# Four chained graph layers with the adjacency in SBUF tiles: tiles of later slabs loaded and used between the row pieces, and the hyperbolic chain run for four slabs at once

### What does this kernel compute?

```python
h = jnp.maximum(_layernorm(x), 0.0); x = x + _L0_gnn_ref(h, adj, W0, b0)
h = jnp.maximum(_layernorm(x), 0.0); x = x + _L1_gnn_ref(h, adj, W1, b1)
h = jnp.maximum(_layernorm(x), 0.0); x = x + _L2_gnn_ref(h, adj, W2, b2)
h = jnp.maximum(_layernorm(x), 0.0); x = x + _L3_gnn_ref(h, adj, W3)

def _L0_gnn_ref(input, adj, W, b):
    A = adj + eye
    D = 1.0 / sqrt(sum(A, axis=1))          # needs all of a row of adj
    return relu((A * D[:, None] * D[None, :]) @ (input @ W) + b)

def _L1_gnn_ref(x, adj, weight, bias):
    h = proj(mobius_matvec(weight, x)); h = proj(mobius_add(h, proj(expmap0(bias))))
    h = proj(expmap0(adj @ logmap0(h)))      # tanh, log and norms of every row
    xt = relu(logmap0(h)); return proj(expmap0(xt))
# L2: the normalized adjacency again, without relu; L3: relu(adj @ (X @ W))
```

### What does the change do?

In the upward sweep, phase r takes, beside column r-1 of slabs r-1 to r+2, all earlier columns of slab r+2. Tiles of up to three slabs below are so loaded between the pieces of row r and multiplied before slab r itself is complete. The row sums of three slabs are open at once, so a third bank (`o_ps`) is used for them. Six slabs in place of four keep a partial sum in SBUF and are finished later. The order of the tiles that close the slabs is changed, the first `hyp` chain runs for the slabs 4 to 7 together (16 columns wide) in place of two chains of 8, and the assumed durations of the scheduler are changed. Number and kind of tiles, products and loads stay.

```diff
-HELD = 4
+HELD = 6
+AHEAD = 2
+SUM_BANKS = AHEAD + 1
+
+def phase(r):
+    far = min(r + AHEAD, SLABS)
+    early = [(far, c) for c in range(r - 1)] if far < SLABS else []
+    return early + [(r - 1, r - 1)] + [(i, r - 1) for i in range(r, min(far, LAST) + 1)]
+
+def first_loads():
+    steps = [("tile", 0, 0)] + [("piece", 0, k) for k in range(LAST)]
+    for r in range(1, SLABS):
+        tiles = [("tile", i, c) for i, c in phase(r) if i != c]
+        own = [("piece", r, k) for k in range(LAST - r)]
+        row = []
+        while own or tiles:
+            if own:
+                row.append(own.pop(0))
+            if tiles:
+                row.append(tiles.pop(0))
+        row.insert(max(0, len(row) - 2), ("tile", r, r))
+        steps += row
+    return steps
...
-    for i in range(SLABS):
-        for c in range(i - 1):
-            add(i, c, first(i), sums=True)
-        if i:
-            add(i - 1, i - 1, first(i - 1))
-            add(i, i - 1, first(i), sums=True)
-    for i, c in [(5, 6), (4, 5), (4, 6), (7, 7), (6, 7), (5, 7), (4, 7)]:
+    for r in range(1, SLABS):
+        for i, c in phase(r):
+            add(i, c, first(i), sums=i != c)
+    for i, c in [(4, 5), (3, 4), (3, 5), (7, 7), (6, 7), (5, 6), (5, 7), (4, 6), (4, 7), (3, 6), (3, 7)]:
         add(i, c, (0, "end"))
-    for i in (3, 2):
-        for c in range(LAST, i, -1):
-            add(i, c, (0, "end"))
+    for c in range(LAST, 2, -1):
+        add(2, c, (0, "end"))
...
-GROUPS = [(6, 2), (4, 2), (2, 2), (0, 2)]
+GROUPS = [(4, 4), (2, 2), (0, 2)]
+WIDE = TILES * max(width for _, width in GROUPS)
...
-US = dict(hi=1.02, lo=1.2, stats0=2.1, ln0=2.0, h0=1.64, rows=2.1, eye=3.3, row_sum=0.9, deg=1.1, deg1=0.2, dpow=1.5, part=0.6,
-          sum=0.7, hT=0.6, times_w=2.1, m=2.1, dot=0.2, turn_h=1.2, hyp1=0.2, hyp1pow=1.7, hypm=0.2, hypmpow=1.7, hyp2=1.9, logs=0.4,
+US = dict(hi=1.02, lo=1.2, stats0=1.5, ln0=1.3, h0=1.64, rows=2.1, eye=1.8, row_sum=0.9, deg=1.0, deg1=0.2, dpow=1.5, part=0.6,
+          sum=0.7, hT=0.6, times_w=1.1, m=2.1, dot=0.2, turn_h=0.7, hyp1=0.2, hyp1pow=1.7, hypm=0.2, hypmpow=1.7, hyp2=1.9, logs=0.4,
           hyp3=1.5, htanh=1.5, hyp4=3.5, hyp4pow=1.7, logs_sum=1.7, hyp5=1.4, mul=1.3, bias=1.2, relu=2.8, postpow=2.0, post=1.2,
-          tanh=1.5, stats=2.1, ln=2.2, h=1.7, send=0.1, turn=2.1, x=2.1, s_hi=0.65, s_lo=0.7)
+          tanh=1.5, stats=1.5, ln=1.8, h=1.7, send=0.1, turn=1.2, x=1.9, s_hi=0.65, s_lo=0.7)
...
-            if sums and i >= 2:
-                after.append(("row_sum", i - 2))
+            if sums and i > SUM_BANKS and g == SUMMED[i][0]:
+                after.append(("row_sum", i - SUM_BANKS))
...
-        row_ps = [m_ps[:, b, :] for b in range(2)]
+        row_ps = [m_ps[:, 0, :], m_ps[:, 1, :], o_ps[:].rearrange("p t f -> p (t f)")]
...
+                if p == 0:
+                    pe.wait_ge(rows_summed, LAST)
```

More of the change, by code:

```diff
@@ L118, in tile_at @@
     return next(g for g, t in enumerate(TILE_ORDER) if t[:2] == (i, c) and layer in [j for j, _ in t[2]])
+SUMMED = [[g for g, t in enumerate(TILE_ORDER) if t[0] == i and t[3]] for i in range(SLABS)]
 def piece_segments(i):
@@ L141, in load_order @@
 def load_order():
[L143 to L155, removed]
+    loads = [("tile", tile_at(i, c, 0)) if step == "tile" else ("piece", i, c) for step, i, c in first_loads()]
     done = {n for n in loads}
@@ L308, in plan @@
             step("PE", 0, ("turn", layer, i), ("sum", layer, i), *([("x", *before_n)] if n and layer == 0 else []),
-                 *([("x", *two_back)] if two_back and layer else []), us=0.9 if layer == 1 else 2.1)
+                 *([("x", *two_back)] if two_back and layer else []), us=0.8 if layer == 1 else 1.2)
             if layer == 1:
@@ L314, in plan @@
                 step("ACT", 0, ("tanh", 1, i), ("post", 1, i))
-            step("DVE", 0, ("x", layer, i), ("tanh" if layer == 1 else "turn", layer, i), us=0.7 if layer == 3 else 2.1)
+            step("DVE", 0, ("x", layer, i), ("tanh" if layer == 1 else "turn", layer, i), us=0.7 if layer == 3 else 1.9)
             if layer == 3:
@@ L463, in build @@
         minus_half = sb("minus_half", [P, TILES])
-        half = sb("half", [P, 2, 2 * TILES])
+        half = sb("half", [P, 2, WIDE])
         stats = sb("stats", [P, TILES, 6])
@@ L472, in build @@
         ln_bias = sb("ln_bias", [P, SLABS, TILES])
[L473 to L478, removed]
+        junk_a, junk_v = o_sb[0][:, 0:F], o_sb[1][:, 0:F]
+        sq = sb("sq", [P, 2, 2, WIDE])
+        nrm = sb("nrm", [P, 2, WIDE])
+        dots = sb("dots", [P, 2, WIDE])
+        hyp = sb("hyp", [P, 28, WIDE])
         bstat = sb("bstat", [P, 16])
@@ L636, in _ @@
             act.wait_ge(consts_landed, 48)
-            nc.scalar.activation(junk_a[:], bias[:, 1, :], ACT.Square, accum_out=bstat[:, 0:1]).then_inc(bias_step, 1)
+            nc.scalar.activation(junk_a, bias[:, 1, :], ACT.Square, accum_out=bstat[:, 0:1]).then_inc(bias_step, 1)
             act.wait_ge(bias_step, 3)
@@ L897, in hyper @@
                     b = stt(V(27), V(13), 2.0, V(19), ALU.mult, ALU.add, need=b)
-                    a = tt(V(28), V(22), V(5), ALU.mult, need=a)
-                    b = tt(V(29), V(27), V(15), ALU.mult, need=b)
-                    a = tt(V(30), V(29), V(28), ALU.add, need=b)
+                    a = tt(V(26), V(22), V(5), ALU.mult, need=a)
+                    b = tt(V(3), V(27), V(15), ALU.mult, need=b)
+                    a = tt(V(6), V(3), V(26), ALU.add, need=b)
                     needs(a)
-                    nc.vector.tensor_scalar(V(17), V(30), TINY2, None, ALU.max).then_inc(hyp_to_pool, 1)
+                    nc.vector.tensor_scalar(V(17), V(6), TINY2, None, ALU.max).then_inc(hyp_to_pool, 1)
                     dve.wait_ge(hyp_to_pool, 3 * q + 3)
@@ L941, in _ @@
             dve.wait_ge(consts_landed, 48)
-            nc.vector.scalar_tensor_tensor(junk_v[:], hyp_b[:, 0, :], 1.0, hyp_b[:, 0, :], ALU.mult, ALU.mult,
+            nc.vector.scalar_tensor_tensor(junk_v, hyp_b[:, 0, :], 1.0, hyp_b[:, 0, :], ALU.mult, ALU.mult,
                                            accum_out=bstat[:, 8:9]).then_inc(bias_step, 1)
@@ L945, in _ @@
             dve.wait_ge(bias_step, 8)
-            nc.vector.scalar_tensor_tensor(junk_v[:], w[:, 1, :], 1.0, hyp_b[:, 0, :], ALU.mult, ALU.mult,
+            nc.vector.scalar_tensor_tensor(junk_v, w[:, 1, :], 1.0, hyp_b[:, 0, :], ALU.mult, ALU.mult,
                                            accum_out=w1x[:, F:F + 1]).then_inc(wb_ready, 1)
@@ L949, in _ @@
             dve.wait_ge(bias_step, 9)
+            dve.wait_ge(wb_ready, 1)
             for step in PLAN["DVE"]:
@@ L976, in _ @@
                         dve.wait_ge(rows_added, i + 1)
-                        dve.wait_ge(unit_used, 2 * tile_at(i, i - 1, 0) + 2)
-                        nc.vector.tensor_tensor(row_part[:], row_part[:], row_ps[i % 2], ALU.add).then_inc(rows_summed, 1)
+                        dve.wait_ge(unit_used, 2 * SUMMED[i][-1] + 2)
+                        nc.vector.tensor_tensor(row_part[:], row_part[:], row_ps[i % SUM_BANKS], ALU.add).then_inc(rows_summed, 1)
                     if i < LAST:
@@ L1053, in unit @@
                 if sums:
-                    if c == 0 and hh == 0 and i >= 3:
-                        pe.wait_ge(rows_summed, i - 2)
+                    if g == SUMMED[i][0] and hh == 0 and i > SUM_BANKS:
+                        pe.wait_ge(rows_summed, i - SUM_BANKS)
                     for t in range(2):
                         for part_of in (hs, ls):
-                            last = nc.tensor.matmul(row_ps[i % 2], mean_r[:], part_of[:, t * SLAB:(t + 1) * SLAB],
-                                                    start=c == 0 and hh == 0 and t == 0 and part_of is hs,
-                                                    stop=c == i - 1 and hh == 1 and t == 1 and part_of is ls)
+                            last = nc.tensor.matmul(row_ps[i % SUM_BANKS], mean_r[:], part_of[:, t * SLAB:(t + 1) * SLAB],
+                                                    start=g == SUMMED[i][0] and hh == 0 and t == 0 and part_of is hs,
+                                                    stop=g == SUMMED[i][-1] and hh == 1 and t == 1 and part_of is ls)
                 for layer, tag in jobs:
```

### Where does the old version spend its time?

How to read it: one execution, slowest core, us unless ns; L and a number is a source line. 1 busy time by engine, 2 the same in 40 slices (tenths; PEclk the granted TensorE clock), 3 DMA queues, 4 the chain that set the end, 5 groups by cost and what they waited for, 6 DMA issues and landing times.

```text
span 946.8 us, 10930 instructions
## 1 busy us (share of the span) xinstructions
PE 834.0 (88%) x3680; PEld 678.7 (72%) x3680; DVE 697.9 (74%) x1315; ACT 623.0 (66%) x1038; POOL 158.5 (17%) x179
## 2 busy tenths in 40 slices
PE   0387999999866999988889999979599999999998
PEld 0266788887645878766668888858488888788886
DVE  5765777668899695888886566479946655698996
ACT  4779875556996675968866645477635544576774
POOL 3222211001320210202121112044300200000000
PEclk9998999999989999979999999999799999999999
DMA  9999997667434456766775555569365555599991
GB/s 373 422 422 421 421 394 273 236 237 283 178 134 178 178 216 216 294 242 239 267 293 189 217 197 200 215 236 354 115 243 193 206 196 205 193 378 349 388 383 42
DMA packets 34760, 246.54 MB, mean 260 GB/s; under 512 B 3856, under 2 KB 3984, under 8 KB 5136
## 3 DMA queue, kind: packets, MB, share of 16 engines
q1 hardware_dynamic: 33552, 243.74, 68.2%
q10 hardware_dynamic: 1152, 2.10, 0.6%
HBM read 243.73 MB, written 2.10 MB: 260 GB/s over the span
## 4 chain that ended last, share of the span: by engine, by line
PE 60%; DVE 15%; ACT 10%; DMA 8%; issue 4%; POOL 2%; ACTq 0%; SPq 0%; DVEq 0%; POOLq 0%
PE acc L1076 18%; PE acc L1079 18%; PE acc L1078 18%; DVE lo L757 7%; PE m_ps L1058 4%; DMA raw<-adj_rows 4%; DMA raw<-adj_tiles 4%; ACT hi L607 3%; ACT h L630 2%; DVE stats L761 1%; DVE relu_o L781 1%; ACT raw L614 1%; ACT s_hi L619 1%; DVE hyp L841 1%; POOL raw L1190 1%
## 5 line engine op out<-in xcount | busy, mean ns | idle before, releaser
L757 DVE TENSOR_TENSOR lo<-raw,hi 128x1024 fp32r<-128x1024 f32 x404 | 484.8, 1229 | 168.4 <-ACT hi L607 163.7
L607 ACT CAST hi<-raw 128x1024 fp32r<-128x1024 f32 x404 | 416.3, 1050 | 252.4 <-PE acc L1079 237.1
L1076 PE MATMUL acc<-hi,s_hi 128*128 128x512 f32 x1024 | 415.0, 405 | 63.6 <-DVE lo L757 51.4
L1079 PE MATMUL acc<-hi,s_lo 128*128 128x512 f32 x1024 | 407.8, 398 | 0.0
L1078 PE MATMUL acc<-lo,s_hi 128*128 128x512 f32 x1024 | 407.5, 398 | 0.0
L1076 PEld LDWEIGHTS acc<-hi,s_hi 128*128 128x128 f32 x1024 | 197.6, 193 | 117.6 <-DVE lo L757 65.0
L1079 PEld LDWEIGHTS acc<-hi,s_lo 128*128 128x128 f32 x1024 | 197.2, 193 | 42.9
L1078 PEld LDWEIGHTS acc<-lo,s_hi 128*128 128x128 f32 x1024 | 197.8, 193 | 40.2
L1190 POOL TENSOR_TENSOR raw<-raw,ident 128x128 f32<-128x128 f32 x64 | 47.8, 776 | 147.0 <-DMA raw<-adj_tiles 98.7
L630 ACT ACTIVATE h<-x,ln_bias,ln_scale 128x128 f32<-128x128 f32 x128 | 52.6, 483 | 28.9 <-POOL ln_bias L1171 27.9
L1169 POOL TENSOR_TENSOR ln_scale<-var_eps,minus_half 128x4 f32<-128x4 f32 x24 | 33.0, 1375 | 185.4 <-DVE minus_mean L771 185.4
(11 more groups left out here) (125 smaller groups left out, 506.7 us busy)
## 6 DMA issues: line engine op xcount, KB each, us to landing
raw<-adj_tiles SPq DMA_DIRECT2D x202, 1024.0 KB, 5.0
raw<-adj_rows SPq DMA_DIRECT2D x28, 1024.0 KB, 12.1
x<-x_rows SPq DMA_DIRECT2D x1, 2048.0 KB, 7.7
out_rows<-x ACTq DMA_DIRECT2D x8, 256.0 KB, 7.1
w<-weights SPq DMA_DIRECT2D x1, 256.0 KB, 7.9
bias<-biases SPq DMA_DIRECT2D x1, 192.0 KB, 8.0
```

What stands on the lines that cost most here:

```text
L607: nc.scalar.copy(hi[:, u % SPLIT, :], raw[:, SLOT[n], hh * UNIT:(hh + 1) * UNIT]).then_inc(hi_ready, 1)
L757: nc.vector.tensor_tensor(lo[:, u % SPLIT, :], src, hi[:, u % SPLIT, :].bitcast(FP32), ALU.subtract).then_inc(lo_ready, 1)
L1076: nc.tensor.matmul(acc[bank][:], s_hi[layer % 2][:, j, :], a, start=run not in started, stop=False)
L1079: last = nc.tensor.matmul(acc[bank][:], s_lo[layer % 2][:, j, :], a, start=False, stop=ends)
```

### What were the times without the change?

| | us |
|---|---|
| median of 3 runs (lowest, highest) | 946.25 (944.41, 946.85) |
| the profiled execution: time, span | 948.58, 946.8 |
| busy PE, DVE, ACT, POOL | 834.0 (88%), 697.9 (74%), 623.0 (66%), 158.5 (17%) |
| TensorE: first matmul of a tile | at 41.50, after an idle 11.96 that `s_lo` ended |
| TensorE: first `deg` matmuls of slabs 0, 1, 2, 3 | at 27.70, 52.11, 69.75, 95.42 |
| TensorE: `deg` matmuls of the last slab | at 216.16 |
| from 20 to 340: waits of TensorE for `lo` ahead of a product | 19.6, in 11 waits |

### What did the forecast say?

Loads were taken as the limit from 48 to 120 us, TensorE from 120 us on. The sum was 946 minus about 11, plus or minus the rest, giving 936 us, range 926 to 945.

### Did it help?

Change in run time: -0.82%.

| | before | after |
|---|---|---|
| median, us (lowest, highest) | 945.36 (944.41, 946.85), 4 runs | 937.3 (936.25, 938.94), 4 runs |
| ratio after / before, 95% interval | | 0.9918 [0.9897, 0.9938] |
| the profiled execution: span | 946.8 | 936.2 |
| TensorE: start of `deg` of the last slab | 216.0 | 211.7 |
| TensorE from 20 to 340: waits for `lo` ahead of a product | 19.6 | 5.1 |

The kernel is 0.8% faster, about 8 us. The two profiled executions are 10.6 us apart (spans of 946.8 and 936.2), since that of the kernel before, 948.58 us, was slower than its median; counts taken from these two traces overstate the gain by some 2 us. In the lines, DVE is VectorE, ACT is ScalarE and PE is TensorE. The first degree matmul of the last slab starts at 216.00 us before, not at 216.16, and the loads hold 420 GB/s up to about 120 us, since the stretch from 120 to 144 us has 392.

A forecast was written before the change was run, and what follows sets the result against it.

The forecast's parts named there:

- its 11 us: Upward sweep: early tiles were to take about 11 us off the 946 us, from an estimate of 10 to 12.
- Where the hole was: Sweep, 48 to 120 us: loads are the limit and TensorE is 76 matmuls short, 16.6 us.
- The size of that gain, 10 to 12 us: Sweep, 48 to 120 us: 10 to 12 of the 16.6 us short on TensorE come back.
- From 120 us on TensorE is the limit, so this gain stays: Sweep after 120 us: the gain is kept, the last degree coming at about 205 in place of 216 us.
- this very bubble: Column 6, near the sweep's end: 2 to 4 us, slab 6 having one tile behind it to hide its degree chain.
- The chain of four slabs: Hyperbolic chain, 264 to 312 us: saves VectorE about 8 us, slab 7 waits for slab 4; 4 us gained to 6 lost.
- The rest: Rest of the program: bound as before, the new order of its steps worth a microsecond or two either way.
- The other side: Before layer 1: TensorE idles 15 us more, the lower clock follows, 950 us; chance of slower 0.11.

### Why the forecast time was right, and which of its steps were not

The forecast was 936 us with a range of 926 to 945; the kernel took 937.3 us. The main cause of the 8 us gained, as measured, is the early tiles, products of later slabs loaded and multiplied between the pieces that are only summed: with the upward sweep put back to one slab after the other and all else left as changed, the kernel took 944.05 us, a ratio of 0.9968 in place of 0.9918, so that 0.50% (plus or minus 0.28), 4.7 us, goes with them. The other 0.32% (plus or minus 0.19), about 3 us, comes with the rest of the change, which was forecast at a microsecond or two. The hit of the sum is in part luck: the sweep gave less than half of its 11 us, and the rest of the change made up a part of it.

- **Where the hole was: right.** The prediction read the stretch from 48 to 120 us, with loads at 420 GB/s and TensorE short of 76 matmuls, as the place of the gain, and said that the same loads in another order would fill it. TensorE has 285 instead of 237 matmuls there when the early tiles alone are added, at the same 421 GB/s.
- **The size of that gain, 10 to 12 us: too large against the kernel before.** The early tiles alone did bring 53 matmuls, 11.6 us, by 120 us. Against the kernel before it was 39, or 8.5 us, since the sweep without early tiles starts slower in its new form: 237 matmuls from 48 to 120 us, with either set of durations about the same (240), against 251 before. One visible difference is that each row of loads now begins with a piece and not with a tile; that this is the reason was not tested.
- **"From 120 us on TensorE is the limit, so this gain stays": failed.** It is the step of the sum that went wrong. The last degree came at 211.7 us, where 205 had been forecast and 216.0 was before. At 216 us the lead had shrunk from 8.5 to 3.3 us. At column 6 too little is left to hide the degree of slab 6: TensorE waits 2.9 us for `s_lo`, and then runs about seven matmuls at the lower clock, 1.4 us more. Without early tiles this wait is not there, and TensorE is busy for all of the 24 us from 192 to 216. The prediction had named this very bubble, of 2 to 4 us at column 6, since slab 6 has only one tile behind it. But its sum took the full 11 us off the last degree and off the time; only if the 11 was meant with the bubble already taken off is it in there, and then the gain ahead of it was forecast at 13 to 15 us and was 8.5. With tiles of only one slab ahead that wait was 2.9 us as well, and the kernel took 942.43 us, ratio 0.9957, although 29 of the 48 matmuls were regained in the start. The remaining 1 us of the 5.2 is no loss: the short degree matmuls of the last slab, 0.95 us, were done by 216 us in the kernel after and were still to come before.
- **The chain of four slabs, put between 4 us gained and 6 lost, nearest to zero: right as far as measured, and the trace shows both sides of the exchange.** With the chain in pairs again the ratio was 0.9919 (plus or minus 0.0031), so up to some 3.5 us either way are not excluded. The four features come together at 298 us; in pairs the first is there at 275 us and the last at 297.6 us. VectorE saves 6.5 us on the chain's values (50.05 against 56.51 us of work on `hyp`) where about 8 had been forecast. With four slabs the chain also starts later, and TensorE has done 800 against 778 large matmuls at 264 us; at 312 us both stand at 891.
- **The rest, "a microsecond or two either way": failed by the medians, twice.** The new order of closing tiles, six slabs held and the chain of four together gave about 3 us (ratio 0.9968 with no early tiles and 0.9961 if the durations are also the old ones), with an interval from 1 to 5 us. And the new assumed durations cost about 5 us, with an interval from 1 to 9: with those of before, and all else as changed, the kernel took 934.05 us, ratio 0.9863. On the kernel before the same new durations did nothing (1.0001). With the old durations the early tiles are worth 0.98% (plus or minus 0.41), 9.3 us, close to the 11 that were forecast for them. So the same result can be told in two ways: the early tiles gave 4.7 us in the kernel as it is, or they gave 9.3 and the new durations took about 5 of them back.
- **The other side, 15 us of idle in front of layer 1: did not come.** TensorE does wait 11.3 us there in one piece, and 5.5 us before it. But from 264 to 312 us all its waits are 19.2 us against 13.9 before, 5.3 us more, and at 336 us it is 28 large matmuls ahead, as it was at 264 us (27). The waits of before in this stretch, and the two long ones after:

```profile
PE acc L1076 <- DVE lo L757: 13.9, 7, 4.5
```

```profile
PE h_ps L1149 <- ACT h L645: 11.3, 1, 11.3
PE o_ps L1115 <- DVE o_sb L1030: 5.5, 1, 5.5
```

What the closing order, the six held slabs and the chain of four bring each, when the others are there, stays open but for the chain. Why the durations matter with early tiles, and by the medians only with them, stays open too. The traces show where TensorE does more with the old ones, but not how much of the 5 us it carries: from 384 to 480 us TensorE waits 18.0 us in 13 waits with the new durations and 17.3 us in 14 with the old, but does 310 matmuls against 329, at a granted clock of 0.93 against 0.98. That cannot be the whole cause, since without early tiles the old durations also do more in this stretch (332 matmuls against 321, at 0.98 against 0.96) and the time is the same, 944.2 against 944.05 us.

### What carries over to other kernels?

When loads limit one stretch and compute the next, loading the later stretch's operands in between moves work into the hole without a byte more; but look for the place where the tail of the reordered sweep has nothing left to hide its dependent chain, since there a part is given back. Batching a chain of small operations brought nothing that could be measured here, where the first consumer then waits for the last producer. Changed durations in a list scheduler are a change of the kernel like any other, and can cost what another part gains: time the old and the new values each with the rest of the change.

### What did the runs show of the hardware that was not expected?

The size of a hole does not settle what it costs on TensorE. Both of these lines follow a wait of 3.2 us for `lo` in the sweep of layer 1. First the kernel after with the scheduler's durations of before, then the kernel after as it is (start, duration, operation, idle before):

```profile
393.54 0.50 PE L1092 MATMUL acc<-hi,s_hi 128*128 128x512 f32 x1 [3.20 <-DVE lo L772]
```

```profile
397.01 0.79 PE L1092 MATMUL acc<-hi,s_hi 128*128 128x512 f32 x1 [3.22 <-DVE lo L772]
```

After the first matmul of 0.50 us the next ones soon start 0.23 us apart, the high clock; after the one of 0.79 us they start 0.43 us apart, the low one. The granted clock from 384 to 408 us is 1.00 and 0.86. The same is seen within one execution, in the kernel after:

```profile
447.07 0.79 PE L1092 MATMUL acc<-hi,s_hi 128*128 128x512 f32 x1 [2.28 <-DVE lo L772]
```

```profile
468.63 0.50 PE L1092 MATMUL acc<-hi,s_hi 128*128 128x512 f32 x1 [2.25 <-DVE lo L772]
```

And a short hole can be enough: in the kernel after, the eight degree matmuls of one column each and 1.39 us of idle at 88 us were followed by eight matmuls at the low clock.

```profile
86.24 0.95 PE L1135 MATMUL h_ps<-ones,hT 128*128 128x1 f32 x8
88.58 0.76 PE L1074 MATMUL o_ps<-hi,mean_r 128*128 128x512 f32 x1 [1.39 <-DVE lo L772]
89.14 0.63 PE L1074 MATMUL o_ps<-lo,mean_r 128*128 128x512 f32 x1
...
92.10 0.40 PE L1094 MATMUL acc<-lo,s_hi 128*128 128x512 f32 x1
```

It need not be so: a hole of 1.40 us ahead of 96.45 us in the same execution was followed by a first matmul of 0.50 us, at the high clock.

The Trainium skill, TensorE: Matmul & The Clock Gate, Part 1: The HAM clock gate, says of this clock that "the default state is throttled, and activity releases the throttle". The traces agree: after each hole whose first matmul takes 0.76 to 0.80 us the matmuls start 0.43 us apart, and 0.23 us apart again some matmuls later. From 384 to 480 us the sum of the idle time, 18.0 us with the changed durations against 17.3 us with those of before, would not have shown that TensorE does 310 matmuls in one kernel and 329 in the other; the granted clock, 0.93 against 0.98, does.
